# Table stores in quarters, gate products of 128 rows and combination weights on GpSimd in a graph, attention and mixture-of-experts layer

## The chip, the cores and the metric

The kernel runs on one core of one Trainium2 chip. A core has five engines that run their own instruction streams and meet at semaphores: TensorE (PE, with its weight loads PEld), VectorE (DVE), ScalarE (ACT), GpSimd (POOL) and SyncE (SP). The metric is the device time of one launch in microseconds, lower is better.

## The reference: what is computed

The layer has 6250 nodes of 256 features, 100000 edges sorted by target, 16 relations and 8 experts of which each node uses two. All is in float32.

```python
xn = layernorm(x)
transformed = einsum('ni,rio->rno', xn, weight)                  # 16 relations
gnn = segment_sum(transformed[edge_type, src] * edge_weight, dst, 6250)
q, k, v = xn @ Wqkv                                               # 8 heads of 32
context = einsum('nhd,nhv->hdv', softmax(k, over nodes), v)
gate = sigmoid(gelu(layernorm(xn) @ Wg1 + bg1) @ Wg2 + bg2)
x = x + gnn + ((q @ context) * gate) @ Wproj + bproj
t = layernorm(x)
top-2 of softmax(t @ router_w.T), renormalised -> combine [node, expert]
out = t + sum_e combine[:, e] * (gelu(t @ w1[e] + b1[e]) @ w2[e] + b2[e])
x = x + out
```

## The kernel before

Each engine's program is written out by hand, with every wait. A tile is 128 nodes; there are 49 (the last has 106). A float32 product is made of three products of a reduced type: high by high, low by high and high by low parts (`three`, L1559 to L1566), so that every operand is split into a high half (a cast on ScalarE) and a low half (a subtraction on VectorE).

**The first phase** (about 42 to 850 us) goes tile by tile. TensorE (`tile_pe`, from L1609) makes the keys, values and gate inputs, and the node's features times the 16 relation matrices in eight steps j (L1576 to L1584), each into one of four PSUM banks. A transpose (L1627) marks each tile once. ScalarE copies the even steps (L766 to L771) and VectorE the odd ones (L1085 to L1090) out of PSUM into `stg`, whose view `stage` has two halves. SP stores (`stores`, L455 to L473) the tile's transposed features (L458), keys and values (L462), then each half of the relation table (L469) as soon as its last two copies are in; `copied` (L410 to L414) names the semaphore that tells of a copy. A copy into a half waits until the half of the tile before is stored. Tiles 24 to 48 ("late tiles") do more: for edges whose sources lie in tiles already stored, GpSimd gathers rows of the table (`early_gathers`, L605 to L622; the gather itself is L618, twelve a tile, with the bias add L583 and a copy of indices L602 between them), ScalarE and VectorE make high and low halves (L794, L1204), and TensorE sums them into their targets with selection matrices (L1604, L1605).

**The second phase** (about 1000 to 1852 us) goes by pairs of tiles. One iteration has eight slots, whose steps stand in one table for all engines (`SLOTS_OF_PAIR`, L1818 to L1831). Three things are interleaved: the edge sums of pair i, the attention part of pair i-1 (marked "+") and the experts of pair i-2 (marked "-"). In each slot GpSimd gathers the table rows of some edges (L718, twenty an iteration; next indices are copied in L697 at slots 3 and 7), `MSGS` makes their halves on ScalarE (L909) and VectorE (L1365), and `SUMS` adds them on TensorE (L1686, L1687), last in the slot. GpSimd also makes the roots of the layer norm (`roots2`, L723 to L728).

The change touches four steps of this table. `GATES` (slot 0, L1702 to L1711) makes the gate's logits on TensorE for both halves of the channels with two products each: L1707 with high weights `wgh` of 128 rows, and L1709 with low weights `wgl` of 64 rows. `TOP` (slot 7, L1434 to L1445) finds the two best experts on VectorE, `WEIGHT` (slot 0, L942 to L944) makes tanh of their gap on ScalarE. `COMB` (slot 0, L1447 to L1459) then builds the combination weights on VectorE in eight small instructions. Behind it stand `COMB_HI` on ScalarE (L956), `COMB_LOW` on VectorE (L1463), first in slot 1, and `ADD 0` (L1490), which adds the first expert's output times its weight to the node. VectorE's order in slot 1 is `COMB_LOW`, `SELECT`, `ADD 0`, `LOW 2`, `MSGS`, `GATE` (L1400), and slot 2 begins with `ADD 1`. TensorE's order there is `LAYER1 3`, `LAYER2 1`, the sums of slot 1, `LAYER1 4`, `LAYER2 2`, the sums of slot 2, `PROJ`.

Of the kernel before, what the change touches and what calls it, by code (L numbers as in the profile page):

```python
# [7 lines left out]
ALU = mybir.AluOpType  # L8
# [3 lines left out]
F32R = mybir.dt.float32r  # L12
# [26 lines left out]
def gps_layer(nc, x, src, dst, rel, norm, Wr, Wqkv, Wproj, bproj, ln_g, ln_b, Wg1, bg1, Wg2, bg2,  # L39
# [19 lines left out]
    STEP = 64  # L59
    SHIFT = 4  # L60
# [35 lines left out]
    with ctx:  # L96
        def sb(name, shape, dt, where=ctx):
            return where.enter_context(nc.sbuf_tensor(name, shape, dt))

        def sem(name):  # L100
            return ctx.enter_context(nc.semaphore(name))
# [16 lines left out]
        wgl = sb("wgl", [G, C], F32R)  # L118
# [96 lines left out]
        stage = stg[:].rearrange("p (h j) c -> p h (j c)", h=2)  # L215
# [82 lines left out]
        tbl_five = sem("tbl_five")  # L298
        tbl_seven = sem("tbl_seven")
        tbl_st = [sem(f"tbl_st{h}") for h in range(2)]  # L300
# [52 lines left out]
        c3_clear = sem("c3_clear")  # L353
        wqc_done = sem("wqc_done")
# [55 lines left out]
        def copied(k, j):  # L410

            if j in (5, 7):
                return (tbl_five if j == 5 else tbl_seven), k + 1
            return (tbl_dve, 2 * k + j // 2 + 1) if j % 2 else (tbl_act, 4 * k + j // 2 + 1)  # L414
# [13 lines left out]
        def _(sp):  # L428
# [26 lines left out]
            def stores(k, i, b):  # L455

                sp.wait_ge(xt_lo, k + 1)
                sp.dma_start(xt_d[bass.ds(k, 1)].rearrange("a p f -> (a p) f"),  # L458
                             halves(xt[b][:].rearrange("p h c n -> p (h c n)"))).then_inc(xt_st[b], 16)

                sp.wait_ge(kv_cp, 2 * k + 2)
                sp.dma_start(kv_d[bass.ds(k, 1)].rearrange("a p f -> (a p) f"), kvs[b][:]).then_inc(kv_st[b], 16)  # L462
                for h in range(2):

                    sp.wait_ge(*copied(k, 4 * h + 2))
                    sp.wait_ge(*copied(k, 4 * h + 3))
# [63 lines left out]
        def _(pool):  # L530
# [108 lines left out]
            pool.wait_ge(tbl_st[0], 16 * KNOWN)  # L639
            pool.wait_ge(tbl_st[1], 16 * KNOWN)  # L640
# [10 lines left out]
            pool.wait_ge(tbl_st[0], 16 * NT)  # L651
            pool.wait_ge(tbl_st[1], 16 * NT)
# [76 lines left out]

            next_indices(0, 0, 2)  # L730
# [8 lines left out]
            roots2(NP - 1, 2)  # L739
            roots2(NP, 1)  # L740


        @block.scalar
        def _(act):
# [21 lines left out]
            def table_out(k, j):  # L766
                if j % 4 == 0:
                    if not isinstance(k, int) or k > 0:
                        act.wait_ge(tbl_st[j // 4], 16 * k)
                act.wait_ge(gnn_mm, 8 * k + j + 1)  # L770
                act.copy(stage[:, j // 4, (j % 4) * 512:(j % 4 + 1) * 512], bank[3 + j % 4][:]).then_inc(copied(k, j)[0], 1)  # L771
# [215 lines left out]
        def _(dve):  # L987
# [53 lines left out]
            def late_weights_low():  # L1041
                dve.wait_ge(setup_act, 9)
                dve.tensor_tensor(rwh[:, :, LO], rwt[:], halves(rwh[:, :, HI]), ALU.subtract)
                dve.tensor_tensor(wgl[:], wg2_raw[0:G], halves(wgh[0:G]), ALU.subtract)
# [40 lines left out]
            def table_out(k, j):  # L1085
                if j in (1, 5):
                    if not isinstance(k, int) or k > 0:
                        dve.wait_ge(tbl_st[j // 4], 16 * k)
                dve.wait_ge(gnn_mm, 8 * k + j + 1)
                dve.tensor_copy(stage[:, j // 4, (j % 4) * 512:(j % 4 + 1) * 512], bank[3 + j % 4][:]).then_inc(copied(k, j)[0], 1)  # L1090
# [343 lines left out]
            def TOP(p, nt):  # L1434
                dve.wait_ge(logit_mm, p + 1)
                got = bank[5][:, 0:nt * 2 * X].rearrange("p (a h e) -> p a e h", a=nt, h=2)
# [7 lines left out]
                for a in range(nt):  # L1444
                    ch.inc(dve.max_index(smallu[:, a, :], top[:, a, :], lg[:, a, :]))  # L1445

            def COMB(p, nt):  # L1447
                dve.wait_ge(dve_chain, ch.n)
                ch.inc(dve.tensor_copy(idf[:, 0:nt], smallu[:, 0:nt]))
                dve.wait_ge(gap_act, p + 1)  # L1450
                ch.inc(dve.tensor_scalar(wa[:, 0:nt], th[:, 0:nt], 0.5, 0.5, ALU.mult, ALU.add))
                ch.inc(dve.tensor_scalar(wb[:, 0:nt], th[:, 0:nt], -0.5, 0.5, ALU.mult, ALU.add))
                dve.wait_ge(dve_chain, ch.n)
                for a in range(nt):
                    ch.inc(dve.tensor_scalar(cb2[:, a, :], iota8[:], idf[:, a, 0:1], wa[:, a:a + 1], ALU.is_equal, ALU.mult))
                    ch.inc(dve.tensor_scalar(lg[:, a, :], iota8[:], idf[:, a, 1:2], wb[:, a:a + 1], ALU.is_equal, ALU.mult))
                dve.wait_ge(dve_chain, ch.n)
                dve.wait_ge(y_add, 2 * X * p + AHEAD)
                dve.tensor_tensor(comb[:, 0:nt], cb2[:, 0:nt], lg[:, 0:nt], ALU.add).then_inc(comb_dve, 1)  # L1459
# [51 lines left out]
            def slot_of(i, s, groups, p1, n1, p2, n2):  # L1511
                if not isinstance(i, int) and s == 0:
                    ch.n = ch.base + CHAIN2 * (i - 2)
                if isinstance(i, int):
                    if i == 0 and s < NT // SLOTS:
                        shifts(s)
                    if i == 1 and s in SPLITS:
                        split_lo(4 + SPLITS.index(s))
                in_slot(i, s, groups, p1, n1, p2, n2, SELECT=SELECT, MSGS=MSGS, WINDOW=WINDOW, LAST_WINDOW=LAST_WINDOW, GATE=GATE,
                        GATE_LOW=GATE_LOW, STATS=STATS, MEAN=MEAN, TURN_LOW=TURN_LOW, TOP=TOP, COMB=COMB, COMB_LOW=COMB_LOW,  # L1520
# [15 lines left out]
        def _(pe):  # L1536
# [165 lines left out]
            def GATES(p, nt):  # L1702
# [3 lines left out]
                for v in range(CC):  # L1706
# [3 lines left out]
                                   hgp[0:G, 0:nt, :].rearrange("p a n -> p (a n)"), start=False, stop=True)  # L1710
# [99 lines left out]
CHAIN2 = 15  # L1810
# [81 lines left out]
```

## Time and profile before

| | us |
|---|---|
| median of three runs | 1845.91 (1845.24, 1845.91, 1852.44) |
| profiled execution, its own time | 1854.3 |
| its span in the trace | 1852.5 |
| TensorE busy in the span | 1706.0 (92%) |
| VectorE busy | 1363.6 (74%) |
| GpSimd busy | 1026.2 (55%) |
| ScalarE busy | 964.3 (52%) |

The mean granted clock of TensorE is 0.966 of its full speed; it is lower between the two phases. The rows that follow are from the profiled execution. "L618" is line 618 of the kernel; "out<-in" names tiles; times are microseconds unless marked ns; what stands in square brackets at the end of a timeline row is the idle time of the engine before it and what ended that.

### The profile page before, as it was taken

The numbers are of one execution on the slowest core, as the hardware profiler recorded it, in microseconds if no ns is written. First come the engines' busy times: TensorE is split into PE (matmuls) and PEld (weight loads), VectorE is DVE, ScalarE is ACT, GpSimd is POOL, SyncE is SP. The second block draws the span as 40 slices with busy tenths as digits, with TensorE's granted clock in tenths as the row PEclk, the third lists the DMA queues.
The fourth block names the chain that finished last, engine by engine and source line by source line (L and its number), as shares of the span: only waits on it lengthen the run. The fifth ranks groups of instructions, "written<-read, shape, count | busy, mean of one in ns | idle before, by whom it ended". The sixth has DMA issues, their size and how long they took to land.

```text
span 1852.5 us, 38739 instructions
## 1 busy us (share of the span) xinstructions
PE 1706.0 (92%) x10756; PEld 1512.4 (82%) x10756; DVE 1363.6 (74%) x3409; ACT 964.3 (52%) x2219; POOL 1026.2 (55%) x1132
## 2 busy tenths in 40 slices
PE   3999999999989999996669999999999999999998
PEld 3788888877777777775568999999999999899998
DVE  5777554467676677663668888888888888888885
ACT  3445222244444444443555666676666666666664
POOL 2223222577777777763356666666656666666640
PEclk9999999999999999997769999999999999999999
DMA  6555654666666666667633333333332333233320
GB/s 201 192 220 227 230 227 192 217 235 216 224 214 226 229 226 221 208 226 276 222 119 91 103 95 100 105 91 94 94 104 91 95 94 104 89 97 92 105 59 15
DMA packets 112967, 290.22 MB, mean 157 GB/s; under 512 B 19751, under 2 KB 47436, under 8 KB 100370
## 3 DMA queue, kind: packets, MB, share of 16 engines
q1 hardware_dynamic: 64146, 169.98, 24.6%
q0 software_dynamic: 40032, 110.39, 20.6%
q10 hardware_dynamic: 8736, 9.20, 1.6%
q8 instruction: 26, 0.43, 0.1%
q14 instruction: 27, 0.22, 0.0%
HBM read 150.57 MB, written 138.92 MB: 156 GB/s over the span
## 4 chain that ended last, share of the span: by engine, by line
PE 73%; DVE 8%; issue 8%; ACT 3%; another core or an unknown queue 3%; DMA 2%; ACTq 1%; DVEq 1%; POOL 0%; SPq 0%; POOLq 0%
PE bank L1564 59%; PE bank L1686 3%; PE bank L1604 2%; PE bank L1687 2%; PE bank L1605 2%; DMA slot<-kv_d 1%; DVE ml L1365 1%; ACTq L752 1%; PE bank L1659 1%; DVE xres L1490 1%; DVE sel L1351 1%; DVE xtp L1405 1%; ACT mh L909 1%; PE bank L1736 1%
## 5 line engine op out<-in xcount | busy, mean ns | idle before, releaser
L718 POOL DMA_INDIRECT stg<-table,idxcur x495 | 527.3, 1065 | 359.2 <-PE bank L1687 151.5
L1564 PE MATMUL bank<-wreg,xt 128*128 128x512 f32 x2352 | 594.6, 404 | 11.5 <-issue 11.3
L1564 PEld LDWEIGHTS bank<-wreg,xt 128*128 128x128 f32 x2352 | 440.5, 192 | 115.1 <-issue 20.5
L618 POOL DMA_INDIRECT raw<-table,idxa x297 | 325.3, 1095 | 119.2 <-issue 78.5
L1564 PE MATMUL bank<-tt,wreg 128*128 128x256 f32 (+1 forms) x2400 | 326.1, 285 | 13.2 <-DVE tt L1431 8.1
L1564 PEld LDWEIGHTS bank<-tt,wreg 128*128 128x128 f32 x2400 | 300.7, 191 | 21.4 <-issue 18.2
L1564 PE MATMUL bank<-wreg,ht 128*128 128x256 f32 x2352 | 316.7, 283 | 0.2 <-DVE ht L1476 0.2
L1564 PEld LDWEIGHTS bank<-wreg,ht 128*128 128x128 f32 x2352 | 295.0, 188 | 0.4 <-DVE ht L1476 0.4
L1090 DVE COPY stg<-bank 128x512 f32<-128x512 f32 x196 | 133.6, 685 | 168.2 <-PE bank L1564 104.7
L771 ACT COPY stg<-bank 128x512 f32<-128x512 f32 x196 | 113.5, 581 | 244.2 <-PE bank L1564 152.1
L1365 DVE SCALAR_TENSOR_TENSOR ml<-stg,nrm,mh 128x256 fp32r<-128x256 f32 x495 | 214.6, 480 | 30.8 <-ACT mh L909 23.7
L965 ACT ACTIVATE raw<-bank,cols 128x256 f32<-128x256 f32 (+1 forms) x400 | 164.1, 461 | 130.4 <-PE bank L1564 104.2
L909 ACT ACTIVATE mh<-stg,nrm 128x256 fp32r<-128x256 f32 x495 | 218.5, 499 | 4.9 <-DMA stg<-table,idxcur 1.9
L1490 DVE SCALAR_TENSOR_TENSOR xres<-bank,raw,xres 128x256 f32 (+1 forms) x392 | 170.3, 474 | 65.0 <-PE bank L1564 42.6
L1686 PE MATMUL bank<-mh,sel 128*128 128x256 f32 x495 | 158.5, 335 | 32.1 <-DVE ml L1365 29.3
L794 ACT ACTIVATE mh_a<-raw,nrm 128x256 fp32r<-128x256 f32 x297 | 129.1, 501 | 85.1 <-DMA raw<-table,idxa 69.0
L970 ACT CAST ht<-raw 128x512 fp32r<-128x512 f32 (+1 forms) x200 | 122.5, 612 | 69.3 <-PE bank L1564 44.6
L1204 DVE SCALAR_TENSOR_TENSOR ml_a<-raw,nrm,mh_a 128x256 fp32r<-128x256 f32 x297 | 127.6, 481 | 28.6 <-issue 17.7
L1476 DVE TENSOR_TENSOR ht<-raw,ht 128x512 fp32r<-128x512 f32 (+1 forms) x200 | 134.5, 673 | 13.3 <-ACT ht L970 11.6
L1686 PEld LDWEIGHTS bank<-mh,sel 128*128 128x128 f32 x495 | 96.0, 194 | 52.6 <-issue 19.1
L1687 PE MATMUL bank<-ml,sel 128*128 128x256 f32 x495 | 136.9, 287 | 0.3 <-issue 0.3
L1564 PEld LDWEIGHTS bank<-wkvg,xt 128*128 128x128 f32 x588 | 96.6, 191 | 29.3 <-issue 6.8
(202 smaller groups left out, 2137.2 us busy)
## 6 DMA issues: line engine op xcount, KB each, us to landing
table<-stg SPq DMA_DIRECT2D x98, 1024.0 KB
kv_d<-kvs SPq DMA_DIRECT2D x49, 257.0 KB
slot<-kv_d SPq DMA_DIRECT2D x49, 257.0 KB
xt_d<-xt SPq DMA_DIRECT2D x49, 256.0 KB
xtp<-xt_d SPq DMA_DIRECT2D x24, 512.0 KB
stg<-table,idxcur POOLq DMA_INDIRECT x495
xres<-in_x POOLq DMA_DIRECT2D x24, 256.0 KB, 3.2
out_x<-xres SPq DMA_DIRECT2D x24, 256.0 KB
```

Of the source, the lines that this page charges most:

```text
L618: pool.indirect_dma_start(ring_a[:, r * EARLY + j, :], None, table[0:LIMIT, :], bass.IndirectOffsetOnAxis(ap=idxa[:, at:at + 1], axis=0)). ...
L718: pool.indirect_dma_start(stg[:, (s % 4) * SUP + j, :], None, table, bass.IndirectOffsetOnAxis(ap=idxcur[:, at:at + 1], axis=0)).then_inc( ...
L794: act.activation(mh_a[:, (r % 2) * EARLY + j, :], ring_a[:, r * EARLY + j, :], ACT.Copy, scale=nrm[:, bass.ds(EB * q + j, 1)]).then_inc(hi ...
L909: act.activation(mh[:, (s % 2) * CUT + j, :], stg[:, (s % 4) * SUP + j, :], ACT.Copy, scale=nrm[:, bass.ds(at + j, 1)]).then_inc(msg_hi, 1)
L965: act.activation(hf[e % 2][:, c * 256:c * 256 + nt * P], bank[2 + e % 2][:, c * 256:c * 256 + nt * P], ACT.Gelu, bias=b1c[:, 2 * e + c:2 * ...
L1090: dve.tensor_copy(stage[:, j // 4, (j % 4) * 512:(j % 4 + 1) * 512], bank[3 + j % 4][:]).then_inc(copied(k, j)[0], 1)
L1365: dve.scalar_tensor_tensor(out=ml[:, m, :], in0=stg[:, (s % 4) * SUP + j, :], scalar=nrm[:, bass.ds(at + j, 1)], in1=halves(mh[:, m, :]), ...
L1476: dve.tensor_tensor(ht[e % 2][:, LO, :, 0:n], cols2(hf[e % 2], n), halves(ht[e % 2][:, HI, :, 0:n]), ALU.subtract).then_inc(h_lo, 1)
L1490: dve.scalar_tensor_tensor(out=xk, in0=bank[6 + e % 2][:, a * C:(a + 1) * C], scalar=comb[:, a, e:e + 1], in1=xk, op0=ALU.mult, op1=ALU.ad ...
L1564: mm = pe.matmul(dst, stat(a, c), mov(b, c), start=(n == 0), stop=(n == 3 * chunks - 1))
L1686: pe.matmul(bank[u % 2][:, 0:C], sel[:, m, :], mh[:, m, :], start=(s % 2 == 0 and j == 0), stop=False)
L1687: mm = pe.matmul(bank[u % 2][:, 0:C], sel[:, m, :], ml[:, m, :], start=False, stop=(s % 2 == 1 and j == PART[1] - 1))
```

## The change

It has three parts. First, `stage` gets four pieces of two copies each. SP stores each piece of 512 KB (4 KB a partition) after its two copies, where it stored halves of 1 MB (8 KB a partition) before; the gate inputs' store follows the second piece. Each copy waits for the store of its piece in the tile before. Two semaphores go and two come, and GpSimd waits for four where it reads the table. Second, `wgl` has 128 rows, the lower 64 of them zero, and the second gate product takes all rows. Third, `COMB` leaves VectorE and slot 0. GpSimd's new `combine` does the same eight instructions, after the first gather of slot 3 (where the index copy L697 stands, ahead of it), and in the tail after the roots. Its waits are: the indices of the two best (`chosen`), tanh (`gap_act`), its own earlier instructions (`weigh`), the last use of the old weights (`y_add`, `c3_lo`). `TOP` on VectorE waits for the weights of the pair before, since it overwrites what they are made from.

```diff
+    PIECES = 4
@@ buffers
-        wgl = sb("wgl", [G, C], F32R)
+        wgl = sb("wgl", [2 * G, C], F32R)
-        stage = stg[:].rearrange("p (h j) c -> p h (j c)", h=2)
+        stage = stg[:].rearrange("p (h j) c -> p h (j c)", h=PIECES)
@@ SP, stores
-                for h in range(2):
-                    sp.wait_ge(*copied(k, 4 * h + 2))
-                    sp.wait_ge(*copied(k, 4 * h + 3))
-                    if h:
-                        sp.wait_ge(*copied(k, 5))
-                    sp.dma_start(table_rows[:, bass.ds(k, 1), h * R // 2 * C:(h + 1) * R // 2 * C].rearrange(
+                for h in range(PIECES):
+                    sp.wait_ge(*copied(k, 2 * h))
+                    sp.wait_ge(*copied(k, 2 * h + 1))
+                    sp.dma_start(table_rows[:, bass.ds(k, 1), h * R // PIECES * C:(h + 1) * R // PIECES * C].rearrange(
                         "p a f -> p (a f)"), stage[:, h, :]).then_inc(tbl_st[h], 16)
-                    if h == 0:
+                    if h == 1:
                         sp.wait_ge(hgt_cp, k + 1)
@@ GpSimd, gathers
+                        if s == 3 and j == 1 and not (isinstance(i, int) and i < 2):
+                            combine(i - 2, 2)
                         if s % 4 == 3 and j == 1:
                             if s == 3:
                                 next_indices(i, 1, min(2, groups // 2 - 2))
@@ GpSimd, new
+            def combine(p, nt):
+                wt = Tally(weigh)
+                wt.n = 7 * p
+                pool.wait_ge(chosen, 2 * p + nt)
+                apart(pool)
+                wt.inc(pool.tensor_copy(idf[:, 0:nt], smallu[:, 0:nt]))
+                pool.wait_ge(gap_act, p + 1)
+                apart(pool)
+                wt.inc(pool.tensor_scalar(wa[:, 0:nt], th[:, 0:nt], 0.5, 0.5, ALU.mult, ALU.add))
+                wt.inc(pool.tensor_scalar(wb[:, 0:nt], th[:, 0:nt], -0.5, 0.5, ALU.mult, ALU.add))
+                pool.wait_ge(weigh, wt.n)
+                apart(pool)
+                for a in range(nt):
+                    wt.inc(pool.tensor_scalar(cb2[:, a, :], iota8[:], idf[:, a, 0:1], wa[:, a:a + 1], ALU.is_equal, ALU.mult))
+                    wt.inc(pool.tensor_scalar(lg[:, a, :], iota8[:], idf[:, a, 1:2], wb[:, a:a + 1], ALU.is_equal, ALU.mult))
+                pool.wait_ge(weigh, wt.n)
+                apart(pool)
+                pool.wait_ge(y_add, 2 * X * p + AHEAD)
+                if not isinstance(p, int) or p > 0:
+                    pool.wait_ge(c3_lo, p)
+                apart(pool)
+                pool.tensor_tensor(comb[:, 0:nt], cb2[:, 0:nt], lg[:, 0:nt], ALU.add).then_inc(comb_dve, 1)
@@ GpSimd, tail
             roots2(NP - 1, 2)
+            combine(NP - 1, 2)
             roots2(NP, 1)
+            combine(NP, 1)
@@ ScalarE and VectorE, table_out (VectorE's had j in (1, 5))
-                if j % 4 == 0:
-                    if not isinstance(k, int) or k > 0:
-                        act.wait_ge(tbl_st[j // 4], 16 * k)
+                if not isinstance(k, int) or k > 0:
+                    act.wait_ge(tbl_st[j // 2], 16 * k)
@@ VectorE, late weights
+                dve.memset(halves(wgl[G:2 * G]), 0.0)
@@ VectorE, TOP
                 dve.wait_ge(logit_mm, p + 1)
+                if not isinstance(p, int) or p > 0:
+                    dve.wait_ge(comb_dve, p)
...
-            def COMB(p, nt):
...
@@ TensorE, GATES
                     mm = pe.matmul(bank[5][:, v * 256:v * 256 + n], wgl[:, v * P:(v + 1) * P],
-                                   hgp[0:G, 0:nt, :].rearrange("p a n -> p (a n)"), start=False, stop=True)
+                                   hgp[:, 0:nt, :].rearrange("p a n -> p (a n)"), start=False, stop=True)
```

## Rows read from the trace of the kernel before

**Rows 1.** Stretches: length, busy PE PEld DVE ACT POOL, clock, DMA share, GB/s.

```profile
200.00:300.00 100.00, 100.00 (x474) 81.92 (x473) 54.61 (x126) 27.41 (x64) 23.36 (x48) 1.00 0.57 222
...
500.00:600.00 100.00, 90.56 (x456) 74.44 (x456) 68.27 (x162) 42.58 (x106) 74.42 (x74) 0.98 0.67 228
...
1200.00:1400.00 200.00, 193.22 (x1505) 184.17 (x1504) 172.87 (x464) 130.59 (x305) 128.66 (x132) 0.99 0.32 98
```

**Rows 2.** L1627 in 400 to 850 (ns min/median/max, first and last start), and the timeline.

```profile
L1627 PE MATMUL bank<-ident,hgn x24: 272/272/273, 401.3 to 837.5; 128*128 128x128 f32 x24
...
417.70 0.27 PE L1627 MATMUL bank<-ident,hgn 128*128 128x128 f32 x1
```

**Rows 3.** The early gathers L618: their line, and their group on the page.

```profile
L618 POOL DMA_INDIRECT raw<-table,idxa x297: 940/951/2713, 359.9 to 827.8; - x149
...
L618 POOL DMA_INDIRECT raw<-table,idxa x297 | 325.3, 1095 | 119.2 <-issue 78.5
```

**Rows 4.** Timeline of POOL around two stores (start, duration, what, idle before).

```profile
517.75 1.32 POOL L618 DMA_INDIRECT raw<-table,idxa  x1 [0.30 <-issue]
...
521.60 0.74 POOL L583 TENSOR_TENSOR xres<-xres,bpb 128x256 f32 x1
...
528.13 2.26 POOL L618 DMA_INDIRECT raw<-table,idxa  x1 [0.30 <-issue]
```

**Rows 5.** Timeline of SP there: the two halves of one tile's table are issued.

```profile
517.29 0.02 SPq L469 DMA_DIRECT2D table<-stg  x1
...
525.05 0.34 SPq L469 DMA_DIRECT2D table<-stg  x1
```

**Rows 6.** Stretches of 1 us there, columns as in rows 1.

```profile
518.00:519.00 1.00, 1.00 (x6) 0.81 (x5) 1.00 (x4) 0.00 (x0) 1.00 (x1) 1.00 0.95 401
```

**Rows 7.** Waits in 400 to 850: us in total, times, longest.

```profile
ACT stg L771 <- remote: 78.3, 16, 7.1
```

**Rows 8.** Timeline of PE: gate products, sums of slots 1 and 2, projection.

```profile
1225.25 0.28 PE L1707 MATMUL bank<-hgp,wgh 128*128 128x256 f32 x1
...
1226.40 0.85 PE L1564 MATMUL bank<-tt,wreg 128*128 128x256 f32 x5
...
1227.91 1.60 PE L1564 MATMUL bank<-wreg,ht 128*128 128x256 f32 x12
1229.35 0.28 PE L1686 MATMUL bank<-mh,sel 128*128 128x256 f32 x1
...
1233.17 0.39 PE L1686 MATMUL bank<-mh,sel 128*128 128x256 f32 x1 [0.32 <-DVE ml L1365]
...
1234.57 1.65 PE L1564 MATMUL bank<-wproj,xtp 128*128 128x256 f32 x12
```

**Rows 9.** Timeline of DVE: combination weights (first and last), GATE and ADD 1.

```profile
1115.62 0.18 DVE L1459 TENSOR_TENSOR raw<-raw 128x16 f32<-128x16 f32 x1
...
1223.57 0.16 DVE L1449 CAST raw<-smallu 128x16 f32<-128x16 uint32 x1
...
1224.92 0.18 DVE L1459 TENSOR_TENSOR raw<-raw 128x16 f32<-128x16 f32 x1
...
1228.44 0.69 DVE L1400 SCALAR_TENSOR_TENSOR scr<-gate,bank 128x512 f32<-128x512 f32 x1
1230.78 0.88 DVE L1490 SCALAR_TENSOR_TENSOR xres<-bank,raw,xres 128x256 f32 x2 [1.64 <-PE bank L1564]
```

**Rows 10.** Timeline of POOL: the index copy of slot 3 in two iterations.

```profile
1114.45 0.20 POOL L697 COPY idxcur<-gidx 128x10 int32 x1
...
1223.00 0.37 POOL L697 COPY idxcur<-gidx 128x10 int32 x1
```

**Rows 11.** Small instructions of POOL by line: ns min/median/max.

```profile
L573 POOL TENSOR_SCALAR small<-mva,rstda x24: 341/447/1024, 14.6 to 346.4; 128x1 f32<-128x1 f32 x24
...
L727 POOL TENSOR_SCALAR small<-small x25: 223/539/662, 944.4 to 1820.1; 128x2 f32<-128x2 f32 x24, 128x1 f32<-128x1 f32 x1
```

**Rows 12.** The second gate product L1709 in 1000 to 1780: first and last start.

```profile
L1709 PE MATMUL bank<-hgp,wgl x44: 380/382/384, 1006.2 to 1778.7; 64*128 64x256 f32 x44
```

More of the change, by code:

```diff
@@ L297, in gps_layer @@
         tbl_dve = sem("tbl_dve")
-        tbl_five = sem("tbl_five")
-        tbl_seven = sem("tbl_seven")
-        tbl_st = [sem(f"tbl_st{h}") for h in range(2)]
+        tbl_st = [sem(f"tbl_st{h}") for h in range(PIECES)]
         kv_st = [sem(f"kv_st{b}") for b in range(2)]
@@ L353, in gps_layer @@
         c3_clear = sem("c3_clear")
+        chosen = sem("chosen")
+        weigh = sem("weigh")
         wqc_done = sem("wqc_done")
@@ L410, in copied @@
         def copied(k, j):
-            if j in (5, 7):
-                return (tbl_five if j == 5 else tbl_seven), k + 1
-            return (tbl_dve, 2 * k + j // 2 + 1) if j % 2 else (tbl_act, 4 * k + j // 2 + 1)
+            return (tbl_dve if j % 2 else tbl_act), 4 * k + j // 2 + 1
         def early_rows(k):
@@ L638, in _ @@
             early_indices(K2, K2 // 2, 0)
-            pool.wait_ge(tbl_st[0], 16 * KNOWN)
-            pool.wait_ge(tbl_st[1], 16 * KNOWN)
+            for h in range(PIECES):
+                pool.wait_ge(tbl_st[h], 16 * KNOWN)
             early_gathers(K2, K2 // 2, 0, (K2 + 1, K2 // 2, 1))
@@ L650, in _ @@
             first_phase_over(pool)
-            pool.wait_ge(tbl_st[0], 16 * NT)
-            pool.wait_ge(tbl_st[1], 16 * NT)
+            for h in range(PIECES):
+                pool.wait_ge(tbl_st[h], 16 * NT)
             pool.wait_ge(flag_ready, 1)
@@ L766, in table_out @@
             def table_out(k, j):
-                if j % 4 == 0:
-                    if not isinstance(k, int) or k > 0:
-                        act.wait_ge(tbl_st[j // 4], 16 * k)
+                if not isinstance(k, int) or k > 0:
+                    act.wait_ge(tbl_st[j // 2], 16 * k)
                 act.wait_ge(gnn_mm, 8 * k + j + 1)
-                act.copy(stage[:, j // 4, (j % 4) * 512:(j % 4 + 1) * 512], bank[3 + j % 4][:]).then_inc(copied(k, j)[0], 1)
+                act.copy(stage[:, j // 2, (j % 2) * 512:(j % 2 + 1) * 512], bank[3 + j % 4][:]).then_inc(copied(k, j)[0], 1)
             def xt_high(k, i, b):
@@ L1043, in late_weights_low @@
                 dve.tensor_tensor(rwh[:, :, LO], rwt[:], halves(rwh[:, :, HI]), ALU.subtract)
-                dve.tensor_tensor(wgl[:], wg2_raw[0:G], halves(wgh[0:G]), ALU.subtract)
+                dve.memset(halves(wgl[G:2 * G]), 0.0)
+                dve.tensor_tensor(wgl[0:G], wg2_raw[0:G], halves(wgh[0:G]), ALU.subtract)
                 low = slice(2 * CW, 2 * CW + X)
@@ L1085, in table_out @@
             def table_out(k, j):
-                if j in (1, 5):
-                    if not isinstance(k, int) or k > 0:
-                        dve.wait_ge(tbl_st[j // 4], 16 * k)
+                if not isinstance(k, int) or k > 0:
+                    dve.wait_ge(tbl_st[j // 2], 16 * k)
                 dve.wait_ge(gnn_mm, 8 * k + j + 1)
-                dve.tensor_copy(stage[:, j // 4, (j % 4) * 512:(j % 4 + 1) * 512], bank[3 + j % 4][:]).then_inc(copied(k, j)[0], 1)
+                dve.tensor_copy(stage[:, j // 2, (j % 2) * 512:(j % 2 + 1) * 512], bank[3 + j % 4][:]).then_inc(copied(k, j)[0], 1)
             def xt_low(k, b):
@@ L1444, in TOP @@
                 for a in range(nt):
-                    ch.inc(dve.max_index(smallu[:, a, :], top[:, a, :], lg[:, a, :]))
-            def COMB(p, nt):
[L1448 to L1459, printed above, removed]
+                    dve.max_index(smallu[:, a, :], top[:, a, :], lg[:, a, :]).then_inc(chosen, 1)
             def COMB_LOW(p, nt):
@@ L1519, in slot_of @@
                 in_slot(i, s, groups, p1, n1, p2, n2, SELECT=SELECT, MSGS=MSGS, WINDOW=WINDOW, LAST_WINDOW=LAST_WINDOW, GATE=GATE,
-                        GATE_LOW=GATE_LOW, STATS=STATS, MEAN=MEAN, TURN_LOW=TURN_LOW, TOP=TOP, COMB=COMB, COMB_LOW=COMB_LOW,
+                        GATE_LOW=GATE_LOW, STATS=STATS, MEAN=MEAN, TURN_LOW=TURN_LOW, TOP=TOP, COMB_LOW=COMB_LOW,
                         BIAS2_ADD=BIAS2_ADD, LOW=LOW, ADD=ADD)
@@ L1808 @@
 FAR_MASKED = 30 + 8
-CHAIN2 = 15
+CHAIN2 = 6
 SPLITS = (0, 1, 4, 5)
```

## The prediction

> **What bounds the kernel now.** I read the share of busy time by stage first, then the instructions of one line of GpSimd, then the timelines around one store and around one set of combination weights. The stages differ. In 200 to 300 us TensorE is busy 100 of 100 us although the DMA engines are busy 0.57 of the time with the table stores; in 500 to 600, where the early edge gathers run too, it is busy 90.56; in 1200 to 1400 it is busy 193.22 of 200 with VectorE at 172.87, ScalarE at 130.59 and GpSimd at 128.66 [rows 1]. So the second phase is TensorE's with little slack, and the late tiles (24 to 48) are where a table store can cost anything.
>
> In the late tiles the transpose of L1627 marks each tile once. Its 24 starts run from 401.3 to 837.5, 436.2 us for 23 tiles or 18.96 each, and the first two stand 16.40 apart [rows 2]. If 16.4 is what TensorE needs, 2.56 us a tile, about 59 us over 23, are lost there. That is the most that part one can return.
>
> GpSimd shows who loses them. A gather of L618 takes 951 ns at the median and 1095 at the mean, 297 of them; the tail reaches 2713 ns [rows 3]. At the median a tile costs GpSimd 12 x (0.95 + 0.30 between two) + 0.74 for the bias add of L583 and about 0.6 for the index copy and gaps, 16.3 us [rows 3, 4], as much as TensorE's 16.4. So a longer gather has no slack to go to. The surplus is (1095 - 951) x 297 = 43 us. The long ones stand behind stores: halves were issued at 517.29 and 525.05 [rows 5], and the gathers of 517.75 and 528.13 took 1.32 and 2.26 us [rows 4]. In 518 to 519 the DMA engines are busy 0.95 at 401 GB/s, at which 1 MB lasts 2.6 us [rows 6], and the copies into the staging buffer L771 waited 78.3 us for something the view can't name [rows 7].
>
> **Part one, the stores in four pieces.** Each piece is 512 KB, 1.3 us at the 401 GB/s above; it leaves after two copies, not four, so the same bytes are spread over the tile, and a copy of the next tile waits for a piece that left earlier. Removed are bursts of 2.6 us, and the wait of a half for its four copies; added are two issues a tile on SP, 98 in all, about 0.03 to 0.34 us each [rows 5], beside which SP has nothing to do, and waits ahead of copies 2, 3, 6 and 7 on pieces of the tile before that are long stored. Queued behind such a wait are the high and low halves of the early gathers, but it replaces one that came later. In tiles 0 to 23, as 200 to 300 shows, TensorE is at 100% [rows 1]: nothing to gain. In the late tiles the surplus of gathers is bounded by 0 (the same bytes block the same time in smaller portions) and 43 us (nothing blocks); the whole loss, 59, is the far end. Whether a gather is held by a burst's length or by its bytes no row decides. I take something under half of the 43, **-20**, because 1.32 behind a lone half and 2.26 behind a half with the two smaller stores after it [rows 4] say that the length of the pile matters. No row excludes a loss either: gathers that stretch by a quarter more, 0.25 x 43 = +11, are the bad end.
>
> The Trainium skill speaks against this part: "DMA: Bandwidth & Descriptors", section Bandwidth, has 1 MB transfers at 341 GB/s and asks to batch to at least 1 MiB. The trace has 401 GB/s in the burst, above that figure, and no transfer of 512 KB; by the rule the sum would have about +11 in place of -20 (rival d).
>
> **Part two, gate products of 128 rows.** The four products run from 1225.25 to the next product at 1226.40, 1.15 us; products with 128 rows each follow one another twelve in 1229.35 - 1227.91 = 1.44 us, 0.12 each [rows 8]. Four cost 0.48: **-0.67** per pair, x 22 in the loop (44 instructions, two a pair [rows 12]) = -14.7. The added 64 rows are zeros, written once before the second phase on VectorE: nothing. The low end: if the spacing belongs to the waits of the products and not to their shape, 0.
>
> **Part three, the weights on GpSimd.** VectorE drops eight instructions from 1223.57 to 1224.92 + 0.18 = 1225.10, 1.53 us [rows 9]. Behind them in order stand ScalarE's cast, the low half, ADD 0, LOW 2, and the messages and the gate product of slot 1. GpSimd begins them where it now begins the index copy of L697, at 1223.00 [rows 10], since the choice and the weights' gap are ready. Price on GpSimd: no row has these forms, so bounds. The two-scalar instruction of L573 takes 341/447/1024 ns, a 128x2 one of L727 223/539/662 [rows 11], the copy 0.37 [rows 10]. Copy 0.33, two for wa and wb 0.5, four with two scalars at 0.45 to 0.54, the sum 0.25, three hand-overs of 0.2 and the pair of waits 0.2: **3.8 us**, ends 3.2 (all at the least) and 5.0 (the long end for the four). Done at 1226.8 against 1225.1: 1.7 late. Where L697 stands nearer to the end, 1114.45 against 1115.62 + 0.18 [rows 9, 10], it is 2.4 late; I weigh the two to 1.9, nearer to the first.
>
> On the path I follow one pair. The gate product of VectorE in slot 1 starts at 1228.44, when the messages of slot 1 are done, and ends at 1229.13; ADD 1 then waits 1.64 for TensorE until 1230.78 [rows 9]. TensorE takes the messages at 1229.35, and those of slot 2 from 1233.17, after a wait of 0.32; the projection follows at 1234.57, so from its arrival at 1232.85 it spends 1.72 on six products that need 6 x 0.12 = 0.72: it is led by VectorE there and has 1.0 to make up [rows 8]. After the change the messages come at 1228.44 + 1.9 = 1230.34. TensorE is there at 1229.35 - 0.67 and waits; it leaves 1.0 later than now, and the 1.0 of slot 2 gives that back. VectorE's own chain decides then: the gate product ends at 1229.13 + 1.9 = 1231.03, past the 1230.78 of ADD 1, so slot 2 and the projection come 0.25 later. That is **+0.25** a pair, x 22 = **+5**: the gates' 0.67 is eaten. By the same steps 3.2 us of price (1.3 late) leave -0.4 a pair (-9), and 5.0 (3.1 late) cost +1.45 (+32); the far end below is the gates' whole gain, -15. What is queued behind the weights on GpSimd: the index copy and the second gather of slot 3, 3.8 later, and the gathers behind them; GpSimd has a third of its time free (128.66 of 200 busy [rows 1]), and their messages are formed a slot or more on: nothing, unless the price is near 5. The new wait of the top-2 step on VectorE asks for weights of the pair before, an iteration old: nothing. In the tail the weights come twice on the bare path, 3.8 against 1.5 less what lies beside other work: **+2** (0 to 5), and the last store of the first phase is half as long, 1.3 us less: **-1**.
>
> **The sum.** -20 + 5 + 2 - 1 = -14. The profiled execution took 1854.3 (span 1852.5), so 1840 on its scale; the median of the runs, 1845.9, is 8.4 lower, so **1832**.
>
> **The rivals.**
> (a) The weights take 5 us on GpSimd. Then slot 1's gate product is the last to end in every pair, +1.45 x 22 = +32. With the stores' 20 and the small terms it gives 1845.9 + 32 + 2 - 21 = 1859, with stores that return 10 1869: **slower**. It decides from 1.65 late on, a price of 3.55, where TensorE's gain is gone. For: the 1024 ns of L573 [rows 11], and the copy of L697, 0.20 at 1114.45 and 0.37 at 1223.00 [rows 10], so a small instruction can take nearly twice its time. Against: the medians.
> (b) The pieces return nothing, since the same bytes hold the gathers as long, or another wait in the late tiles stands at the same place: +5 + 2 = 1853, **the same**. For: smaller portions, same engines. Against: the length of the long gathers.
> (c) The late tiles fall to 16.4 to 17.2: -40 to -59, with the rest at +6 1793 to 1812, **faster**. For: tiles at 16.40 exist in the trace. Against: GpSimd's 16.3 leaves no room.
> (d) Smaller stores move slower and their 98 extra completions hold SP: gathers stretch by a quarter, +11, with +7 from the rest 1864, **slower**. Against: the DMA engines have a third of the time free in the late tiles [rows 1].
> (e) The weights take 3.2: phase two -9, sum -28, 1818, **faster**.
>
> **How the numbers follow.** Forecast 0.45 (1820 to 1845), a 0.15, b 0.17, c 0.10, d 0.05, e 0.08. What a measurement of this kernel can tell from no change is about 0.5%, 9.2 us: faster below 1836.7, slower above 1855.1. Of the forecast's 0.45 I put 0.07 above 1836.7. So faster 0.38 + 0.10 + 0.08 = 0.56, the same 0.17 + 0.07 = 0.24, slower 0.20. The range leaves out most of c's far end and the upper half of a and d: 1802 to 1860. The forecast's own range is 1820 to 1845, with both signs in the whole.
>
> **What would show it.** L618's mean near 1.02 us and L1627 at about 18.1 us a tile: part one right; 1.09 and 18.9: (b). The four gate products 0.48 us apart: part two. The eight instructions on GpSimd from wait to last end 3.8 us, and TensorE's wait ahead of the sums of slot 1 about 1 us where it had none: part three; GpSimd's own time of 5: (a). An iteration, 36.8 us now (44 starts, two an iteration, from 1006.2 to 1778.7 [rows 12]), at 37.0. Wrong would be above all a price of the small instructions outside 3.2 to 5.0, since each 0.1 us beyond 3.55 is worth 2.2 us over the loop.

## The result, and the profile after

The changed kernel takes 1866.8 us (median of 10 runs, 1862.25 to 1871.55) against 1849.2 for the kernel before, run beside it: a ratio of 1.0102, 95% interval 1.0079 to 1.0125. That is about 18 us **slower**; the forecast was 1832, faster, with a range of 1802 to 1860. The profiled execution took 1881.35 us, 15 more than its median, so its phases are read for their shape and not added up. "Before" differed between sets of runs (medians of 1823 to 1852 us); every ratio below is taken within its own set.

Stretches of the changed kernel, with the columns of [rows 1]:

```profile
500.00:600.00 100.00, 93.67 (x476) 78.75 (x474) 70.67 (x165) 44.31 (x109) 75.98 (x75) 0.97 0.71 226
1200.00:1400.00 200.00, 188.97 (x1474) 179.00 (x1472) 160.96 (x412) 126.60 (x298) 136.28 (x176) 1.00 0.31 94
```

The loss shows in the second row: TensorE, busy 193.22 of 200 in [rows 1], is at 188.97. The early gathers have not moved: their group on the page (busy us, mean ns, idle before) has the mean that [rows 3] had, 1095 ns. The third row is the transpose that marks a late tile: (840.2 - 414.6) / 22 = 19.35 us a tile in this long execution, against 18.96.

```profile
L615 POOL DMA_INDIRECT raw<-table,idxa x297 | 325.1, 1095 | 125.7 <-issue 79.9
...
L615 POOL DMA_INDIRECT raw<-table,idxa x297: 940/959/2742, 358.9 to 834.9; - x149
...
L1639 PE MATMUL bank<-ident,hgn x23: 272/272/273, 414.6 to 840.2; 128*128 128x128 f32 x23
```

The second gate product in the loop (first and last start), against [rows 12]:

```profile
L1721 PE MATMUL bank<-hgp,wgl x44: 278/280/285, 1015.2 to 1805.7; 128*128 128x256 f32 x44
```

From the first to the 21st pair this is (1805.7 - 1015.2 - 0.24) / 21 = 37.63 us an iteration; [rows 12] give (1778.7 - 1006.2 - 0.63) / 21 = 36.76 by the same count (0.24 and 0.63 lie between the two products of a pair). So 0.87 more an iteration, x 21 = 18 us, the size of the loss. (The loop also starts 9.0 us later in this execution, 1015.2 against 1006.2; whether the stores do that is tried below.) Both edits of the loop do what they say. TensorE's timeline over one pair, which answers to [rows 8]:

```profile
1241.95 0.28 PE L1719 MATMUL bank<-hgp,wgh 128*128 128x256 f32 x1
...
1242.42 1.59 PE L1576 MATMUL bank<-tt,wreg 128*128 128x256 f32 x12
...
1245.93 0.39 PE L1698 MATMUL bank<-mh,sel 128*128 128x256 f32 x1 [0.49 <-DVE ml L1389]
...
1246.67 1.57 PE L1576 MATMUL bank<-tt,wreg 128*128 128x256 f32 x12
1248.08 1.60 PE L1576 MATMUL bank<-wreg,ht 128*128 128x256 f32 x12
```

The four gate products take 1242.42 - 1241.95 = 0.47 us, where they took 1.15. GpSimd's timeline over the same pair, with the weights between two gathers:

```profile
1238.89 0.94 POOL L717 DMA_INDIRECT stg<-table,idxcur  x1 [0.30 <-issue]
1239.83 0.36 POOL L735 CAST raw<-smallu 128x16 f32<-128x16 uint32 x1
...
1242.77 0.22 POOL L751 TENSOR_TENSOR raw<-raw 128x16 f32<-128x16 f32 x1 [0.37 <-POOL raw L744]
...
1243.59 1.23 POOL L717 DMA_INDIRECT stg<-table,idxcur  x1 [0.47 <-POOL idxcur L694]
...
1250.79 0.95 POOL L717 DMA_INDIRECT stg<-table,idxcur  x1 [0.30 <-issue]
1253.39 0.94 POOL L717 DMA_INDIRECT stg<-table,idxcur  x1 [1.66 <-remote]
```

The weights cost 1242.99 - 1239.83 = 3.16 us, against 1.53 on VectorE, about twice as much, and end 1.04 after the first gate product; on VectorE they ended 0.15 ahead of it (1225.10 in [rows 9], 1225.25 in [rows 8]). The Trainium skill ("GPSIMD Engine Reference", section 4.1 Engine selection) puts two-input elementwise work on GpSimd at about twice VectorE's time and one-input work at roughly line rate. Instructions this small show something else: the one two-input sum takes 0.22 us against 0.18, the one-input cast 0.36 against 0.16 [rows 9].

What the forecast did not see stands in the last three rows. Six gathers, held up behind the weights, run from 1243.59 to 1251.74 with 0.3 us between them. And in that time what TensorE has finished reaches the others late. ScalarE's first activation of expert 4 and VectorE's next sum:

```profile
1251.73 0.84 ACT L989 ACTIVATE raw<-bank,cols 128x256 f32<-128x256 f32 x2 [2.33 <-remote]
```

```profile
1252.64 0.88 DVE L1502 SCALAR_TENSOR_TENSOR xres<-bank,raw,xres 128x256 f32 x2 [1.08 <-remote]
```

The twelve products that the activation reads started at 1246.67 and were done by 1248.24; VectorE's low half of expert 2, its other wait, was done at 1245.48; ScalarE was free from 1249.40. It starts at 1251.73, as the gathers end. "Remote" is the view's word for a release that it can't name, here because no instruction that raises the semaphore ended shortly before. The trace also has the times at which semaphores are raised: the one of these products is raised at 1251.71, 3.5 us after their end and 0.02 before ScalarE starts. So the signal is late, not the engine that waits for it. Of TensorE's signals in the loop that can be matched to their product, 31% come more than 0.5 us after its end in the kernel before and 39% in the changed one; of ScalarE's and VectorE's signals 4% at most. In the changed kernel it is 52% of those whose product ends within a stream of gathers and 12% of the others (38% and 14% in the kernel before).

The rows that follow are waits over the loop (us, times, longest), changed kernel first, kernel before second:

```profile
ACT raw L989 <- remote: 80.9, 33, 3.1
DVE c L1475 <- ACT c L980: 59.6, 21, 3.9
...
PE bank L1698 <- DVE ml L1389: 31.8, 40, 1.6
```

```profile
ACT raw L965 <- remote: 22.9, 10, 3.1
...
PE bank L1686 <- DVE ml L1365: 9.1, 15, 1.1
```

ScalarE's nameless waits for expert products went from 22.9 to 80.9 us, TensorE's waits for messages from 9.1 to 31.8. The same 21 iterations as stretches, kernel before first:

```profile
1006.20:1778.70 772.50, 747.72 (x5800) 709.56 (x5799) 667.61 (x1809) 503.67 (x1178) 486.82 (x505) 1.00 0.32 96
```

```profile
1015.20:1805.70 790.50, 741.74 (x5800) 704.97 (x5799) 637.94 (x1638) 500.29 (x1175) 534.25 (x673) 1.00 0.31 94
```

TensorE's idle time rose from 772.50 - 747.72 = 24.8 to 48.8 us, and 22.7 of these 24 are its waits for messages. The gathered rows themselves are not late: ScalarE, which reads them first, sits idle 4.7 us in all ahead of these steps.

```profile
L933 ACT ACTIVATE mh<-stg,nrm 128x256 fp32r<-128x256 f32 x495 | 218.5, 499 | 4.7 <-issue 2.0
```

VectorE also waits 2.8 us a pair for the weights (59.6 / 21). Whether that or the late signals cause the loss had to be tried.

### The profile page after: what moved, and what is told of

It is laid out like the page before. It is cut to its first block, busy times and chain, and to the rows that moved or that the text cites. A ratio compares the mean times of both kernels' runs of the same rounds, so it can differ in the third digit from the quotient of the medians.

```text
span 1879.8 us, 39310 instructions
## 1 busy us (share of the span) xinstructions
PE 1702.2 (91%) x10756; PEld 1513.3 (80%) x10756; DVE 1330.9 (71%) x3212; ACT 962.2 (51%) x2219; POOL 1084.3 (58%) x1330
## 4 chain that ended last, share of the span: by engine, by line
PE 21%; issue 10%; ACT 7%; POOL 6%; DVE 4%; another core or an unknown queue 4%; DMA 2%; ACTq 1%; DVEq 0%; SPq 0%; POOLq 0%
PE bank L1576 14%; POOL stg L717 3%; ACT mh L933 3%; PE bank L1698 3%; ACT raw L989 2%; PE bank L1699 2%; DVE ml L1389 1%; DMA slot<-kv_d 1%; POOL raw L744 1%; PE bank L1736 1%; PE bank L1671 1%; PE bank L1748 1%; POOL raw L743 1%; ACT gate L942 1%
## 5 line engine op out<-in xcount | busy, mean ns | idle before, releaser
L1576 PEld LDWEIGHTS bank<-wreg,xt 128*128 128x128 f32 x2352 | 446.2, 195 | 103.4 <-issue 6.4
L615 POOL DMA_INDIRECT raw<-table,idxa x297 | 325.1, 1095 | 125.7 <-issue 79.9
L1576 PE MATMUL bank<-tt,wreg 128*128 128x256 f32 (+1 forms) x2400 | 322.3, 284 | 12.0 <-DVE tt L1455 6.6
L1698 PE MATMUL bank<-mh,sel 128*128 128x256 f32 x495 | 165.8, 347 | 55.3 <-DVE ml L1389 53.2
```

What stands on the lines that cost most here:

```text
L615: pool.indirect_dma_start(ring_a[:, r * EARLY + j, :], None, table[0:LIMIT, :], bass.IndirectOffsetOnAxis(ap=idxa[:, at:at + 1], axis=0)). ...
L1576: mm = pe.matmul(dst, stat(a, c), mov(b, c), start=(n == 0), stop=(n == 3 * chunks - 1))
L1698: pe.matmul(bank[u % 2][:, 0:C], sel[:, m, :], mh[:, m, :], start=(s % 2 == 0 and j == 0), stop=False)
```

## The experiments

The theories, as the expectations name them. **W**: the weights come too late for slot 1 (the mechanism of my forecast and of rival a). **Q**: GpSimd's queue, delayed and bunched behind the weights, costs, whenever the weights come. **H**, a sharper form of Q: while GpSimd runs gather instructions closely, TensorE's signals reach their waiters late. **B**: the stores' bytes, not their length, hold the gathers. **S**: the pieces cost by themselves, the 9 us by which the loop starts later.

**Each part alone.** The diffs are the parts of the change.

> Only part one: stores of four pieces. If the changed kernel's loop starts 8.9 us later because of the pieces (theory S: the stores cost by themselves), +5 to +9 us. If the gathers are held by the bytes of the stores and not by their length, as the unchanged mean of 1095 ns in the changed kernel says (theory B), within 4 us of before. My forecast had -20.

> Only part two: gate products of 128 rows. Four products take 0.47 us in place of 1.15 in the changed kernel's trace. If TensorE's time alone sets the loop, -0.68 x 22 = -15 us. If a wait behind it takes the time back, 0 to -5.

> Only part three: weights on GpSimd. Theory W (the weights come too late for slot 1, and that is all): in the changed kernel they end 1.1 us after the first gate product, so at most about +0.5 us a pair, +10 us. Theory Q (GpSimd's queue: gathers and roots behind the weights come later and closer together): the loop's 0.88 a pair and the gates' 0.67 that it ate, 1.55 x 22 = +34 us.

> Parts one and two, the weights back on VectorE. If part three alone is what costs and the pieces do nothing, as with the gates alone: -15 us. If the pieces cost 5 to 9, -6 to -10.

| kernel | us | ratio to before (1823.3) |
|---|---|---|
| pieces alone | 1821.85 | 0.9989 (0.9971 to 1.0007) |
| gates alone | 1817.77 | 0.9967 (0.9952 to 0.9982) |
| weights alone | 1853.19 | 1.0157 (1.0134 to 1.0179) |
| pieces and gates | 1817.32 | 0.9968 (0.9948 to 0.9988) |

The pieces do nothing, as B expected, and S falls; that the stores' bytes hold the gathers is not shown by it. The gates return 6 us of 15. The weights alone cost 29, near Q's 34 and well beyond the 10 that W allowed. Singly the three add up to +22, near the 18 of the whole. Pieces and gates together beat the kernel before by what the gates give.

**The delay without the weights, and the weights without the delay.** In the first kernel VectorE keeps the weights, and GpSimd does eight like instructions on spare tiles:

```diff
+                        if s == 3 and j == 1 and not (isinstance(i, int) and i < 2):
+                            filler(i - 2, 2)
```

> The kernel before, weights on VectorE as they were; GpSimd does eight instructions of the same shapes on spare tiles at the place of the weights in slot 3, so its queue is delayed alike and nothing waits for the result. Theory W (late weights cost): no change, 0 to +3 us. Theory Q (the delayed and bunched GpSimd queue costs): +20 to +30 us, as with the weights on GpSimd alone (+29).

The time is 1867.71 against 1848.1, 1.0109 (1.0077 to 1.0141): **+20 us** with no one waiting for the result. Its GpSimd timeline shows the same place and length, 1231.56 to 1234.71:

```profile
1231.56 0.34 POOL L742 CAST dm_i<-dm_u 128x16 f32<-128x16 uint32 x1
...
1234.31 0.40 POOL L752 TENSOR_TENSOR dm_o<-dm_c,dm_l 128x16 f32<-128x16 f32 x1 [0.18 <-POOL dm_l L749]
```

ScalarE's nameless waits for expert products, 22.9 us in the kernel before, are there:

```profile
ACT raw L993 <- remote: 60.6, 25, 3.3
```

In the second kernel the weights stay on VectorE and come late there; GpSimd is as it was:

```diff
+                for a in (0, 0, 0):
+                    ch.link(dve, dve.tensor_scalar(cb2[:, a, :], iota8[:], idf[:, a, 0:1], wa[:, a:a + 1], ALU.is_equal, ALU.mult))
                 dve.wait_ge(y_add, 2 * X * p + AHEAD)
```

> The kernel before, weights on VectorE, made later there by three chained small instructions (repeating one of the eight), about 1.1 to 1.3 us, while GpSimd's queue stays as it was. Theory W: the weights' lateness is the cost of part three, so it shows here too, +15 to +25 us. Theory Q/H: at most a few us, 0 to +8, as the steps of my forecast give for weights 1.1 us late.

```profile
1218.09 0.94 DVE L1459 TENSOR_SCALAR raw<-iota,raw,small 128x8 f32<-128x8 f32 x3
1219.17 0.17 DVE L1461 TENSOR_TENSOR raw<-raw 128x16 f32<-128x16 f32 x1
```

The three instructions put the last sum off by 1219.17 - 1218.09 = 1.08 us, about what the change did (1.04 + 0.15). Over the pairs of the loop the weights end 0.97 us after the first gate product at the median, against 1.03 in the changed kernel, and the nameless waits stay where they were:

```profile
ACT raw L965 <- remote: 20.6, 9, 3.1
```

The time is 1848.05 against 1851.67, 0.9981 (0.9957 to 1.0005): **nothing**. So W falls: weights that late cost nothing by themselves, and a GpSimd that is busy for three microseconds in slot 3 costs 20 with the weights on time. That the weights alone cost 29, nine more than the filler, stays unexplained; the two ran in different sets.

**The weights one gather earlier.**

```diff
-                        if s == 3 and j == 1 and not (isinstance(i, int) and i < 2):
+                        if s == 3 and j == 0 and not (isinstance(i, int) and i < 2):
```

> Part three alone, but the weights stand ahead of the first gather of slot 3 and not of the second, 1.25 us earlier, so they end about where VectorE ended them. Theory W: the cost of part three (+29) goes, 0 to +5. Theory Q: it stays, +20 to +35, since one more gather is behind them.

1859.93 against 1848.1, 1.0056 (1.0034 to 1.0079): +10 to +12. Neither number was met: the cost has not gone, as W would have it, and is half of what Q expected. After what the late weights on VectorE showed, I put the difference down to the place of the gathers behind; that was not tried by itself.

**The roots ahead of their gather.** GpSimd makes the layer norm's roots behind the first gather of slot 7, which comes later too.

```diff
+                    if s == ROOTS_SLOT and not (isinstance(i, int) and i < 1):
+                        roots2(i - 1, 2)
                     if s >= 4 or not isinstance(i, int) or i > 0:
                         pool.wait_ge(edge_mm, 8 * i + s - 3)
```

> Part three alone, with the layer norm's roots ahead of the first gather of slot 7 and of its wait. In part three alone ScalarE's normalisation starts 19.4 us after the gate products and 17.8 without the part. If the roots' place in the delayed queue is a link of the loss (Q), the cost falls from +29 to +10 to +20. Theory W: no change, +29.

1863.55 against 1848.1, 1.0089 (1.0057 to 1.012): +16. ScalarE's wait for the roots in the loop, weights alone first, this kernel second:

```profile
ACT scr L960 <- DVE small L1457: 23.8, 17, 1.9
```

```profile
ACT scr L960 <- DVE small L1457: 2.8, 11, 0.3
```

The link is gone and more than half of the cost is not; the filler, in the same set, cost 20. How much the link took away is not settled: the weights alone (+29) ran in another set, where the kernel before was faster, and the intervals of the two ratios, 1.0134 to 1.0179 and 1.0057 to 1.012, do not meet.

**A gap in the stream.** The two gathers of slot 5 wait one slot longer:

```diff
-                        pool.wait_ge(edge_mm, 8 * i + s - 3)
+                        pool.wait_ge(edge_mm, 8 * i + s - (2 if s == 5 else 3))
```

> Part three alone, with the two gathers of slot 5 waiting for the sums of one slot later, so that the six gathers behind the weights no longer run without a break. If TensorE's signals reach ScalarE and VectorE late while gathers run closely (Q), the first activation of expert 4, 9.9 us after the gate products in part three alone and 7.3 without it, comes at about 8, and the cost falls from +29 to +5 to +20. Theory W: no change, +29.

1925.97 against 1848.1, 1.0418 (1.0385 to 1.0451): **+78 us**, where less than 29 was expected. The waits of the loop, weights alone first, with the gap second:

```profile
ACT raw L995 <- remote: 95.2, 39, 3.0
...
DVE xres L1508 <- remote: 19.0, 24, 1.0
...
ACT ht L1000 <- remote: 8.3, 6, 2.0
```

```profile
ACT ht L1000 <- remote: 63.7, 29, 2.9
DVE xres L1508 <- remote: 57.7, 29, 2.5
...
ACT raw L995 <- remote: 3.1, 1, 3.1
```

The wait that the gap was made for is gone, 95.2 to 3.1. But the two gathers of slot 5 now run together with the three of slot 6, five without a break (GpSimd's timeline over one pair, first and last of them):

```profile
1218.77 0.94 POOL L722 DMA_INDIRECT stg<-table,idxcur  x1 [2.33 <-PE bank L1705]
...
1224.26 0.95 POOL L722 DMA_INDIRECT stg<-table,idxcur  x1 [0.30 <-issue]
```

The lateness went with them, to the casts and the sums (8.3 to 63.7 and 19.0 to 57.7). H's mechanism was met and its forecast was not, neither size nor sign: late signals stand where the stream stands, and there they cost more.

**No gathers.** In the loop each gather becomes a plain load of 128 fixed rows from the same queue, so the messages are of wrong rows:

```diff
+                        if not isinstance(i, int):
+                            pool.dma_start(stg[:, (s % 4) * SUP + j, :], table[0:P, :]).then_inc(gath[s % 4], 16)
+                            continue
```

> The kernel before, but in the loop of the second phase each indirect gather of 128 rows is a plain load of the first 128 rows of the table, same bytes, same queue of waits (the messages are then of wrong rows). If TensorE's signals come late because GpSimd runs gather instructions (theory H), ScalarE's activations and VectorE's sums no longer wait beyond the end of the products, and the loop runs at TensorE's own pace, -5 to -25 us. If the DMA traffic is what holds them back, the waits stay and the time too.

> Part three alone with the same plain loads in the loop. Theory H: GpSimd's delay has nothing to bunch, so part three costs 0 to +8 us against the kernel with plain loads and the weights on VectorE. Theory W: it costs as much as with gathers, +20 to +30 against that kernel.

> Part two with plain loads in the loop in place of the gathers (wrong rows). The kernel with plain loads and gate products of 64 rows took 34.60 us an iteration, TensorE without a gap. Theory H: nothing holds the signals, so the gates' 0.67 a pair comes in full: 33.9 us an iteration, -15 against that kernel. If something other than late signals ate the gain, 34.5.

| plain loads, with | us | before of its set | ratio |
|---|---|---|---|
| nothing else | 1803.81 | 1851.33 | 0.9746 (0.9691 to 0.9801) |
| weights on GpSimd | 1803.81 | 1851.33 | 0.9755 (0.9703 to 0.9807) |
| gates of 128 rows | 1790.65 | 1851.67 | 0.9674 (0.9636 to 0.9711) |

The first kernel's stretch, and the second gate product in the three (first and last start), each in its own fence in the order of the table:

```profile
1000.00:1700.00 700.00, 699.99 (x5581) 675.97 (x5580) 640.07 (x1743) 486.55 (x1136) 260.75 (x486) 1.00 0.34 102
...
L1712 PE MATMUL bank<-hgp,wgl x44: 380/382/384, 1004.4 to 1732.2; 64*128 64x256 f32 x44
```

```profile
L1730 PE MATMUL bank<-hgp,wgl x42: 380/382/384, 1032.6 to 1726.1; 64*128 64x256 f32 x42
```

```profile
L1713 PE MATMUL bank<-hgp,wgl x42: 278/280/285, 1035.1 to 1718.2; 128*128 128x256 f32 x42
```

The bytes are the same, and so are the number and sizes of the DMA packets (112967 on both pages); the DMA share is 0.34 against 0.32 in [rows 1]. TensorE has no gap in 700 us. An iteration takes (1732.2 - 1004.4 - 0.63) / 21 = 34.63 us, 2.1 below [rows 12]. The late signals are gone: 1% of TensorE's come over 0.5 us after their product, and ScalarE's nameless waits shrink from 22.9 to 3.1 us, with the weights on GpSimd to 4.0:

```profile
ACT raw L968 <- remote: 3.1, 1, 3.1
```

```profile
ACT raw L998 <- remote: 4.0, 2, 3.1
```

The weights on GpSimd then cost nothing, (1726.1 - 1032.6 - 0.63) / 20 = 34.64, so the small instructions there do no harm by themselves. But the weights are also in time, 0.04 after the first gate product at the median, so this pair speaks for Q or H and not against W; the late weights on VectorE do that. With the gates an iteration takes (1718.2 - 1035.1 - 0.24) / 20 = 34.14: they return 0.49 of the 0.67, not the whole that H expected (33.9). It is 13 us between the medians of the two sets, where with gathers it was 6. So most of what ate part two's gain goes away with the gathers, and it is not the amount of their traffic.

**No early gathers.** The same in tiles 26 to 47 of the first phase (wrong rows again).

```diff
+                        if not isinstance(k, int):
+                            pool.dma_start(ring_a[:, r * EARLY + j, :], table[0:P, :]).then_inc(gath_a[r], 16)
+                            continue
```

> The kernel before, but the early gathers of tiles 26 to 47 are plain loads of the first 128 rows (wrong rows). If the stores' bytes hold the late tiles, they stay at 18.9 us each and the time is that of before. If the gather instructions do (by their own length, as my forecast had it, or by holding back TensorE's signals), the tiles fall towards 16.4, -35 to -55 us.

1793.49 against 1851.33, 0.9711 (0.9662 to 0.9761). A stretch, and the transpose that marks a tile:

```profile
500.00:600.00 100.00, 100.00 (x534) 85.19 (x533) 83.21 (x190) 52.76 (x126) 45.12 (x87) 1.00 0.77 260
...
L1630 PE MATMUL bank<-ident,hgn x23: 272/272/272, 414.6 to 779.5; 128*128 128x128 f32 x23
```

(779.5 - 414.6) / 22 = 16.59 us a tile, and TensorE at 100 of 100 with the stores in halves and the DMA engines busier than before, 0.77 against 0.67 [rows 1]. So 16.4, the forecast's time of a tile without waits, was near, and the stores do not hold the late tiles; the gather instructions do, with their own time or with late signals. Which of these, the run does not tell, since a plain load is also shorter on GpSimd.

**Two tries at a better place.** Part two, with every gather waiting one slot longer:

```diff
-                        pool.wait_ge(edge_mm, 8 * i + s - 3)
+                        pool.wait_ge(edge_mm, 8 * i + s - 2)
```

> Part two alone, with every gather of the second phase waiting for the sums of one slot later, so that each stream of gathers stands elsewhere against the products. Theory H: part two's lost gain of some 9 us moves with the place of the streams: -15 if they come to stand where nothing waits, slower than part two alone (-6) by 5 to 20 if the streams of three come to stand where expert products are waited for. If the streams don't matter: -6.

1923.96 against 1851.33, 1.0401 (1.0361 to 1.044). The waits show another cause than the one that I was after:

```profile
DVE small L1426 <- POOL small L728: 73.2, 18, 4.7
```

The roots stand behind the first gather of slot 7 and now wait with it, 73.2 us in all, and the normalisation with them. So this run says nothing on H. The last one lets GpSimd pause for three chained small instructions ahead of the third gather of a slot:

```diff
+                        if s % 2 == 0 and j == 2 and not isinstance(i, int):
+                            pause(4 * (i - 2) + s // 2)
```

> Part two, and GpSimd pauses from gathers for about 1.2 us (three chained small instructions) after the second gather of each slot with three. Theory H: TensorE's signals get through at the pause, so the waits behind streams of three shrink; GpSimd has 11 us an iteration to spare and gives 4.8 of them. -5 to -10 beyond part two's -6 if the pauses come ahead of what is waited for; 0 to +10 if the longer streams undo it.

1869.14 against 1851.67, 1.0121 (1.0086 to 1.0155): +17 to +22, worse than part two alone by more than 20. This pause does not pay; why was not tried. No version was found that beats the gates alone or with the pieces.

## Why the prediction was wrong, point by point

- **What bounds the kernel.** TensorE in the second phase: right, and where it had gaps they were other engines' lateness. "GpSimd shows who loses" the late tiles: right about the engine, wrong about the cause. The forecast had taken the stores' length as what makes a gather long; the mean stayed at 1095 ns with stores of half the length. The page of the kernel before already spoke against it: the gathers of the second phase, where no table is stored, have nearly the same mean, 1065 ns.

```profile
L718 POOL DMA_INDIRECT stg<-table,idxcur x495 | 527.3, 1065 | 359.2 <-PE bank L1687 151.5
```

- **Part one, -20.** Measured: -1.5 us, the interval from -5 to +1 (0.9971 to 1.0007 of 1823). The step that failed is "the length of the pile matters", read out of two gathers, each behind one store. Rival b had the number right; its reason, that the same bytes hold the gathers as long, is not shown. The Trainium skill's rule against it ("DMA: Bandwidth & Descriptors", section Bandwidth: batch to at least 1 MiB) would by my estimate have made it a loss of 11, and there was none either: in this kernel 512 KB stores cost what 1 MB stores do.
- **Part two, -0.67 a pair.** The price was right (0.47 for four against 0.48). That it would be eaten was forecast, but by the weights. Alone, with the weights on VectorE, it gave 6 of 15 us, and it gave 13 where there were no gathers (0.9746 to 0.9674, over two sets).
- **Part three, price.** 3.16 us, just under my low end of 3.2; I had taken 3.8. The four two-scalar instructions take about 0.4 each, under the 0.45 of my low end; those with two constants 0.19, and the hand-overs less than I gave them. With the low price my path gave -9 us for the loop. It came to +18 in the profiles, and the low price was not the reason.
- **Part three, path.** This is the step that decided: "What is queued behind the weights on GpSimd ... nothing, unless the price is near 5." I had priced the moved gathers by when their data is needed, and found slack. The data was in time. What they cost is that they run closely one behind another at another time, and that TensorE's signals reach the others late meanwhile. In place of "nothing" the runs have 20 us for the same delay on GpSimd without the weights (the filler) and 29 for the weights alone. On the path that I did follow the runs agree with my steps: weights 1.1 us late without the gates' gain let slot 1's gate product end at 1229.13 + 1.1 = 1230.23, ahead of the 1230.78 of ADD 1, so they cost nothing, and late weights on VectorE cost nothing.
- **Rival a**, slower through the weights at 5 us, had the sign and not the mechanism; its chance of 0.15 was for a price that did not come.
- **Tail, +2; end of the first phase, -1.** From the last pair of the loop to the end the changed kernel takes 1879.8 - 1805.7 = 74.1 us, the kernel before 1852.5 - 1778.7 = 73.8 [rows 12], with the gates' gain of one more pair in it: 0.3 to 1.0 more, at the low side of the tail's +2 (0 to 5). The -1 can't be seen beside an interval that is 6 us wide.

## What to carry to other kernels

When work moves into a queue, price where everything behind it will then run, not only whether its results are still in time: here a GpSimd delay that no one waited for cost 20 us, and weights that came a microsecond later on VectorE cost none. To tell the two, run the delay without the work (a filler) and the lateness without the delay. And before a cause is read out of a few long instructions (gathers behind stores here), look whether instructions of that kind are as long where the cause is absent: the gathers of the second phase were.

## What was not expected of the hardware

While indirect gathers run closely on GpSimd, TensorE's semaphores are raised late, and engines that wait for them start late: 3.5 us after the products' end in the pair shown, as the stream of six gathers ended. With plain loads of the same bytes in their place TensorE ran 700 us without a gap, at 34.63 us an iteration instead of 36.76, and late tiles took 16.59 us instead of 18.96. A gather of 128 rows holds GpSimd for about 0.95 us, the plain load for 0.55:

```profile
1199.61 0.55 POOL L719 DMA_DIRECT2D stg<-table  x1
```

So the gather instruction, and not the amount of its traffic, is tied to the lateness. By which way it delays the signals is open: a plain load also leaves GpSimd idle for longer and reads the same 128 rows each time, and no run had gather instructions without their transfers.
